# Fused conv, attention and expert block on one core: fewer tap additions on TensorE, small steps moved between the engines in every stage

### What is the reference?

```python
x = x + _L0_conv_ref(_gn(x), ...)        # deformable conv on the group-normalised input
t = _to_tokens(x)
t = t + _L1_attn_ref(_ln_t(t))           # softmax(t t^T) t, no weights
t = t + _L1_ffn_ref(_ln_t(t), ...)       # router, best 2 of 8 experts

def _forward(x, ...):                    # _L0_conv_ref: 8 images of 16x16x32, 8 groups, 3x3 taps
    x_proj = x @ w_in + b_in
    x1 = depthwise_conv3x3(x) + dw_b;  x1 = gelu(layernorm(x1))
    offset = x1 @ w_off + b_off
    mask = softmax((x1 @ w_msk + b_msk).reshape(n, H, W, G, P), axis=-1)
    sampled = _grid_sample_nhwc(img, grids)          # bilinear, at tap place + offset
    out = (sampled * m[..., None]).sum(2)
    return out @ w_out + b_out
```

### What was edited?

Stage by stage, the change does this:

- Group norm: VectorE no longer makes `x_segvar`. PE sums the segments' own variances with a second set of weights (`chan_mean_32`, one more VectorE instruction at the start) right after the means, then the squared deviations into the same bank. Three warm matmuls instead of four stand before the last sum, and the one before the conv is gone. `xnT` is made in two halves, and the conv waits for a half at a time.
- Hats: the lower hats of chunk 2 go from ScalarE to VectorE, behind its last upper hats. GpSimd's masks and iotas for the last stages move behind its two pair additions.
- Taps: rows 0, 1 and 2 have one more piece of products each. PE adds the first piece of row 2 before the coefficients of row 4. At the end VectorE adds `tx` 3 of row 4 to `tx` 2, and PE adds that sum last, 4 instructions fewer; the pairs are threaded between the pieces of row 4.
- ScalarE centres the output weights, makes a second copy of the experts laid out (channel, expert), and takes the reciprocal of the denominators as exp(-ln).
- Experts: images 2 and 6 use that copy, so that VectorE's sum over experts reads 8 neighbours; image 5's gates come before image 2's sum.

```diff
-PIECES = (((0, 2), (2, 5)), ((0, 5),), ((0, 5),), ((0, 5),), ((0, 2), (2, 4), (4, 5)))
+PIECES = (((0, 2), (2, 4), (4, 5)), ((0, 2), (2, 5)), ((0, 2), (2, 5)), ((0, 5),), ((0, 2), (2, 4), (4, 5)))
-WARM = {"start": 5, "group sums": 5, "squares": 4, "normalised": 1, "hats": 30, "layer norm": 2,
+WARM = {"start": 5, "group sums": 5, "squares": 3, "hats": 30, "layer norm": 2,
...
+        expert_by_channel = x_rows[:, 0:NE * C].rearrange("p (c e) -> p c e", e=NE)
...
-        ACT_LOWER = (2, 3)
+        ACT_LOWER = (3,)
+        VECTOR_LOWER = 2
+        GROUP_VAR = 5
+        BY_CHANNEL = (2, 6)
...
# GpSimd: tile_mask, expert_b_bd, priority, coord_x, coord_ky, part_no, pixel_no
# stand behind the two additions of L510, no longer ahead of the hats
...
# TensorE
+            def over_segments(weights, bank, even, odd, first=True, last=True):
+                mean = weights[:, :, :].rearrange("p q c -> p (q c)")
+                pe.matmul(pbank(bank, NI), mean, even, start=first, stop=False, skip_group_check=True)
+                return pe.matmul(pbank(bank, NI), mean, odd, start=False, stop=last, skip_group_check=True)
...
-            over_segments(0, x_stats[:, :, 1], x_stats[:, :, 4]).then_inc(x_mean, 1)
+            over_segments(chan_mean, 0, x_stats[:, :, 1], x_stats[:, :, 4]).then_inc(x_mean, 1)
+            over_segments(chan_mean_32, GROUP_VAR, x_stats[:, :, 2], x_stats[:, :, 5], last=False)
             keep_warm(7, WARM["squares"])
             pe.wait_ge(x_segments, 1)
-            over_segments(64, x_segvar[:, :, 0], x_segvar[:, :, 1]).then_inc(x_var, 1)
+            over_segments(chan_mean, GROUP_VAR, x_devsq[:, :, 0], x_devsq[:, :, 1], first=False).then_inc(x_var, 1)
...
-            keep_warm(7, WARM["normalised"])
-            pe.wait_ge(x_normed, 1)
             for b in range(4):
+                pe.wait_ge(x_normed, 1 + b // 2)
...
             add_weights(3)
+            pe.wait_ge(taps_ready, pieces_ready(2, 0))
+            add_taps(2, range(*PIECES[2][0]))
             add_weights(4)
-            add_row(2)
+            add_row(2, done=1)
             pe.wait_ge(taps_ready, pieces_ready(PAIRED, len(PIECES[PAIRED]) - 1))
             add_taps(PAIRED, (4,))
-            add_row(4)
-            for pair in range(2):
-                pe.wait_ge(taps_paired, pair + 1)
-                ins = add_taps(PAIRED, (2 * pair,), end=(pair == 1))
-            ins.then_inc(taps_used, 1)
+            pe.wait_ge(taps_ready, pieces_ready(4, 0))
+            add_taps(4, (0, 1))
+            pe.wait_ge(taps_paired, 1)
+            add_taps(PAIRED, (0,))
+            pe.wait_ge(taps_ready, pieces_ready(4, 2))
+            add_taps(4, (4,))
+            pe.wait_ge(taps_paired, 2)
+            add_taps(PAIRED, (2,)).then_inc(taps_used, 1)
+            pe.wait_ge(last_paired, 1)
+            add_taps(4, (2,), end=True).then_inc(taps_used, 1)
...
-                                    expert4[q * C:(q + 1) * C, :, :], start=True, stop=True)
+                                    (expert_by_channel if n in BY_CHANNEL else expert4)[q * C:(q + 1) * C, :, :], start=True, stop=True)
...
# ScalarE, behind x_ctok (L970); the lower hats of chunk 2 are gone from its loop
+            for i in range(4):
+                ins = act.activation(tok_q[:, i, :], w_out_bd[:, i, :], ACT.Copy, accum_out=w_mean[:, i:i + 1])
...
+            act.activation(w_mean[:, :], w_mean[:, :], ACT.Copy, scale=-1.0 / C).then_inc(w_mean_ready, 1)
...
+            for i in range(4):
+                ins = act.activation(w_out_c[:, i, :], w_out_bd[:, i, :], ACT.Identity, bias=w_mean[:, i:i + 1])
...
+            act.activation(expert_by_channel[:, :, :], expert4[:, :, :].rearrange("p e c -> p c e"), ACT.Copy).then_inc(expert_turned, 1)
+            act.wait_ge(den_ready, 1)
+            then(act.activation(rden[:, :], den[:, :], ACT.Ln))
+            act.activation(rden[:, :], rden[:, :], ACT.Exp, scale=-1.0).then_inc(rden_ready, 1)
...
# VectorE
-            v.scalar_tensor_tensor(out=x_segvar[:, :, :], in0=x_stats[:, :, 2:6:3], scalar=1.0 / 32, in1=x_devsq[:, :, :],
-                                   op0=ALU.mult, op1=ALU.add).then_inc(x_segments, 1)
+            v.tensor_tensor(x_devsq[:, :, :], x_dev[:, :, :], x_dev[:, :, :], ALU.mult).then_inc(x_segments, 1)
...
-            v.tensor_tensor(xnT[:, :, 1:1 + H, :], xc,
-                            gn_rstd[:, :].unsqueeze(1).unsqueeze(1).to_broadcast([P, 4, H, NI]), ALU.mult).then_inc(x_normed, 1)
+            for half in range(2):
+                b = slice(2 * half, 2 * half + 2)
+                v.tensor_tensor(xnT[:, b, 1:1 + H, :], xc[:, b],
+                                gn_rstd[:, :].unsqueeze(1).unsqueeze(1).to_broadcast([P, 2, H, NI]), ALU.mult).then_inc(x_normed, 1)
...
+            v.wait_ge(abs_ready, VECTOR_LOWER + 1)
+            v.tensor_scalar(hats_of(VECTOR_LOWER, 0), offsets_of(VECTOR_LOWER), -1.0, 0.0, ALU.mult, ALU.max).then_inc(vector_lower_ready, 1)
+            v.wait_ge(vector_lower_ready, 1)
...
             products(4)
-            v.wait_ge(den_ready, 1)
-            v.reciprocal(rden[:, :], den[:, :]).then_inc(rden_ready, 1)
-            v.wait_ge(late_ready, 2)
-            then(v.tensor_reduce(w_mean[:, :], w_out_bd[:, :, :], AX, ALU.add))
-            v.scalar_tensor_tensor(out=w_out_c[:, :, :], in0=bcast(w_mean[:, :], 2, C), scalar=-1.0 / C, in1=w_out_bd[:, :, :],
-                                   op0=ALU.mult, op1=ALU.add).then_inc(w_out_c_ready, 1)
+            v.wait_ge(taps_ready, pieces_ready(TW - 1, 1))
+            pair = taps[:, (TW - 1) % SLOTS, 2, :, 0:NI * pixels_of(TW - 1)[1]]
+            v.tensor_tensor(pair, pair, taps[:, (TW - 1) % SLOTS, 3, :, 0:NI * pixels_of(TW - 1)[1]], ALU.add).then_inc(last_paired, 1)
...
+                if n in BY_CHANNEL:
+                    v.tensor_tensor(gated_by_channel(ga, q, q + 1), pbank(EXPERT[n]).rearrange("p (h c e) -> p h c e", h=HALVES, e=NE),
+                                    bcast(by_image[:, q, :, :], 2, C), ALU.mult).then_inc(gated_ready, 1)
...
-                v.tensor_reduce(moe[:, ga, q, :, :], by_channel, AX, ALU.add).then_inc(vector_summed, 1)
+                v.tensor_reduce(moe[:, ga, q, :, :], gated_by_channel(ga, q, q + 1), AX, ALU.add).then_inc(vector_summed, 1)
...
             gated_experts(4)
+            gated_experts(5)
             sum_experts(2)
-            gated_experts(5)
             sum_experts(3)
```

### Where does the old version spend its time?

How to read it: one execution, slowest core, us unless ns; L and a number is a source line. 1 busy time by engine, 2 the same in 40 slices (tenths; PEclk the granted TensorE clock), 3 DMA queues, 4 the chain that set the end, 5 groups by cost and what they waited for, 6 DMA issues and landing times.

```text
span 82.1 us, 1760 instructions
## 1 busy us (share of the span) xinstructions
PE 70.6 (86%) x655; PEld 58.5 (71%) x655; DVE 54.7 (67%) x103; ACT 42.8 (52%) x141; POOL 48.4 (59%) x78
## 2 busy tenths in 40 slices
PE   1999999999599999899799999997797989999600
PEld 1989879867399988698799989775444767666200
DVE  1141530363996899999997996646235758999950
ACT  0353200499669256969994000365993430299910
POOL 5107089998599699999999997000003500248920
PEclk9999999999999999999999999999999999999555
DMA  0412182004870000000000000000000000000014
GB/s 0 131 43 57 26 168 28 10 8 140 241 198 0 8 4 0 0 0 4 0 0 8 4 0 0 0 0 8 0 0 0 0 0 8 0 0 0 0 33 95
DMA packets 5607, 2.51 MB, mean 31 GB/s; under 512 B 4623, under 2 KB 5135, under 8 KB 5599
## 3 DMA queue, kind: packets, MB, share of 16 engines
q1 hardware_dynamic: 4895, 2.14, 10.8%
q10 hardware_dynamic: 704, 0.26, 1.2%
HBM read 0.95 MB, written 0.26 MB: 15 GB/s over the span
## 4 chain that ended last, share of the span: by engine, by line
PE 26%; DVE 25%; ACT 5%; issue 3%; POOL 2%; POOLq 1%; DVEq 0%
PE ps L654 10%; DVE prod L313 6%; DVE image_all L1144 6%; DVE image_all L1346 4%; PE ps L643 4%; PE ps L775 3%; ACT image_all L1002 3%; POOL image_all L529 2%; PE ps L785 2%; PE ps L793 2%; PE ps L756 1%; DVE prod L1367 1%; PE ps L694 1%; PE ps L718 1%; PE ps L702 1%
## 5 line engine op out<-in xcount | busy, mean ns | idle before, releaser
L538 PE MATMUL ps<-wide_ident 128*128 128x128 f32 x104 | 15.8, 309 | 1.8 <-POOL wide_ident L396 1.8
L538 PEld LDWEIGHTS ps<-wide_ident 128*128 128x128 f32 x104 | 14.3, 218 | 3.2 <-POOL wide_ident L396 1.8
L1144 DVE TENSOR_TENSOR image_all<-ps,images 128x896 f32<-128x896 f32 (+4 forms) x8 | 13.2, 1690 | 0.4 <-PE ps L643 0.4
L654 PE MATMUL ps<-wide_ident,image_all 128*128 128x128 f32 (+2 forms) x92 | 11.2, 275 | 0.9 <-DVE image_all L1144 0.9
L654 PEld LDWEIGHTS ps<-wide_ident,image_all 128*128 128x128 f32 (+2 forms) x92 | 10.0, 139 | 1.6 <-DVE image_all L1144 1.6
L643 PE MATMUL ps<-wide_ident,prod 128*128 128x128 f32 x81 | 9.9, 275 | 0.1
L520 POOL TENSOR_TENSOR prod<-prod,tok 128x256 f32<-128x256 f32 x2 | 1.9, 962 | 12.9 <-DVE prod L1296 12.9
L643 PEld LDWEIGHTS ps<-wide_ident,prod 128*128 128x128 f32 x81 | 8.8, 141 | 0.8 <-DVE prod L313 0.6
L309 POOL TENSOR_TENSOR my<-prob,hat 128x384 f32<-128x384 f32 x8 | 7.9, 1012 | 0.7 <-DVE ps L309 0.7
L313 POOL TENSOR_TENSOR prod<-my,hat 128x1152 f32<-128x1152 f32 x3 | 8.0, 2652 | 0.2
L313 DVE TENSOR_TENSOR prod<-ps,hat 128x1152 f32<-128x1152 f32 x6 | 7.9, 1350 | 0.1
(11 more groups left out here) (199 smaller groups left out, 143.9 us busy)
## 6 DMA issues: line engine op xcount, KB each, us to landing
images<-images SPq DMA_DIRECT2D x2, 300.0 KB, 4.2
images<-images SPq DMA_DIRECT2D x2, 280.0 KB, 3.6
x_tok<-in_x SPq DMA_DIRECT2D x4, 64.0 KB, 3.6
x_rows<-in_x SPq DMA_DIRECT2D x1, 128.0 KB, 2.8
x_rows<-in_x ACTq DMA_DIRECT2D x1, 128.0 KB, 3.2
expert<-in_expert_w SPq DMA_DIRECT2D x4, 32.0 KB
out_dram<-prod SPq DMA_DIRECT2D x2, 64.0 KB, 2.2
out_dram<-prod ACTq DMA_DIRECT2D x2, 64.0 KB, 2.5
```

The costliest lines, as they stand in the source:

```text
L538: pe.matmul(pbank(bank, P), ident, ident, start=True, stop=True)
L654: ins = pe.matmul(ps[0:last, SAMPLED, c * NJ:(c + 1) * NJ], taps[:, ty % SLOTS, tx, c, 0:last], ident, start=(ty == 0 and tx == 0 and c == ...
L1144: v.tensor_tensor(taps[:, ty % SLOTS, t0:t1, :, y0 * NI:y1 * NI], bcast(coef_rows(ty, t0, t1).rearrange("p (t j) -> p t j", j=P)[:, :, y0 ...
```

### How fast was the old version?

| | |
|---|---|
| median of 3 runs | 83.26 us (83.23 to 83.63) |
| the profiled execution's own time | 83.83 us |
| its span, first to last instruction | 82.1 us |
| busy: PE, DVE, ACT, POOL | 70.6, 54.7, 42.8, 48.4 us |

### What was predicted before the run?

No single engine bounds the kernel; each edit is judged by what ends last in its stage. Group norm 0.05, hats -0.02, taps 0.78, experts 0.2 sum to 1.0 us, off the median 83.26: 82.3 us, range 81.8 to 83.0.

### What happened to the run time?

The kernel now needs 1.4% less time.

The changed kernel takes 81.98 us (median of 4 runs, 81.72 to 82.14) against 83.25 (4 runs, 83.05 to 83.63), a ratio of 0.9856 with a 95% interval of 0.9816 to 0.9895: 1.2 us faster, 0.9 to 1.5. The forecast was 82.3, with 81.8 to 83.0 around it. Single runs of several kernels here took 2 to 3 us more than the rest; the comparisons leave them out, and where such a run was profiled, half clock inside the conv accounts for most of it (see `undo_tail`).

The account below looks back on a forecast made before the run.

Parts of the forecast that it names:

- Taps: Tap stage: earlier products (0.26), 4 TensorE instructions fewer (0.47) and small gaps gain 0.78 us, bounds 0.45 and 0.95.
- The wait of row 0: Tap stage: TensorE's 0.37 us wait for row 0's products ends, but only some 0.1 of it is left as gain.
- Experts: End of kernel: 0.74 us off VectorE's sums, but ScalarE and GpSimd end nearly as late, so gain 0.2, bounds 0 and 0.3.
- Hats: Hats stage: VectorE's added 0.74 us instruction fits a 0.88 hole; gain 0, taken as -0.02, bounds -0.1 and 0.
- the sign of being right: Hats: no VectorE idle time above 0.2 us before L309, one of the listed signs that the forecast holds.
- Reciprocal and output weights: ScalarE beside the taps: new steps of 3.5 to 5.2 us, done by 49.2, all hidden as VectorE asks at 50.2.
- Group norm: Stage before the conv: last sum 0.24 us later, mostly won back by xnT's halves; gain 0.05, bounds -0.15 and +0.2.
- stand on the same queue and nearly cancel: Group norm: reason given for taking 0.05 us as the gain of both edits.
- the removed step: Group norm: VectorE's dropped x_segvar (0.17 us) buys 0.06 at most, as TensorE's queue decides.
- Rival 1: VectorE and GpSimd hold each other at xnT (0.6 us lost, 82.9) and perhaps the new addition (0.05); chance 0.27.
- Rival 2: End of taps: the chain GpSimd pair, VectorE pair, TensorE ends later than thought; gain 0.5, time 82.8, chance 0.12.
- Rival 3: TensorE falls to half clock in the conv after an idle gap, up to 3.8 us more; 84.2 and up, chance 0.04.

Follow-up runs that it names:

- undo_tail: Changed kernel with the experts as before: no turned copy for images 2 and 6, image 5's gates behind image 2's sum; 82.51 us, ratio 0.9865.
- undo_norm: Changed kernel with the group norm stage as before (x_segvar on VectorE, 4 + 1 warm matmuls, xnT in one instruction); 82.09 us, ratio 0.9869.
- after_again: The changed kernel run once more, unedited; 82.06 us, ratio 0.987.
- add_alone: Changed kernel with GpSimd's second pair addition started only behind VectorE's addition; 83.07 us, one run.
- warm_back: Changed kernel with the one warm matmul back between the bias and the conv; 82.08 us, ratio 0.9855, two of 8 runs at 84.1 and 84.2.
- no_vector_pair: Changed kernel without VectorE's addition of row 4's column shifts 2 and 3, TensorE adding both; four runs 85.01, 84.78, 85.07, 82.11 us.

### Why was the prediction right, step by step?

**Taps: right in mechanism, 0.65 and not 0.78.** `products(3)` started 16.70 behind the first weights (42.36 - 25.66), forecast 43.64 - 26.91 = 16.73. The products of row 4 ended at 47.52, and on the clock of before (+1.25) that is 48.77, forecast 48.82. The wait of row 0 moved to row 2's coefficients (0.36), as VectorE's weights come no earlier; I had left 0.1 gained there. What was mis-sized is TensorE's end: the last 24 instructions start where I said (46.05 + 1.25 = 47.30, forecast 47.35) but take 3.05 where I had 2.8 + 0.07. My 24 x 0.117 = 2.8 came out right by luck, 24 x 0.11 and the fixed end of 0.16. The wait didn't: the weight loads stand still 0.25 us for the third piece (they reach it at 47.33, it is there at 47.52), and I allowed 0.07 because I counted by the matmuls, ahead of which the loads run.

**Experts: 0.22, forecast 0.20.** It went as told: two sums at 0.68 and not 1.03 are 0.7 off VectorE, and a new wait of 0.27 for ScalarE's image 7, ahead of the last sum, is the largest part of what is given back.

**Hats: -0.04, forecast -0.02.** VectorE's instruction fitted the hole; what is left of the hole is 0.25 (L313 in the changed kernel), a little over the 0.2 that I had set as the sign of being right.

**Reciprocal and output weights: hidden, as forecast.** ScalarE's new steps ran from 42.66 to 46.19, 3.5 us (forecast 3.5 to 5.2), and were done long before 49.14.

**Group norm: 0.07 to 0.36, forecast 0.05.** The step that failed is that both edits "stand on the same queue and nearly cancel". I had the last sum 0.24 later and 0.29 won back behind it. With a slow start it was so, but for one term: the sum starts 0.21 later (4.08 behind `bn_stats` in `undo_tail`, 3.87 before) and 0.37 is won back. Of these, the halves of `xnT` give the 0.27 that I counted (the conv starts 0.57 behind `xnT` and not 0.84), and 0.10 comes from the weight load that now runs ahead, which I hadn't counted. With a fast start the sum comes only 0.06 later than in `undo_norm` (2.92 and 2.86), since there it waits for an `x_segvar` that GpSimd holds; and 0.42 is won back, as GpSimd holds the old `xnT` too (0.79 and not 0.69). I had put the removed step at 0.06 at most, from a profile in which it met no one.

**The sum.** At equal pace 0.65 + 0.22 - 0.04 + (0.07 to 0.36) = 0.9 to 1.2, forecast 1.0, measured 1.2 (0.9 to 1.5) and 1.1 by `after_again`. The number is in part luck: the taps brought 0.13 less than forecast and group norm up to 0.3 more. The span of the changed profile, 80.0, was forecast at 81.1, and the conv at 11.1 to 11.2 where it started at 9.90: most of the difference is the pace of the warm work (1.12 us for the ten), of which medians 1.3 apart can hold little. The profile of before was a long one, 83.83 against a median of 83.26; taking the difference off the median and not off the profile was what kept the forecast near.

**The rivals.** Rival 1 (VectorE held by GpSimd) is shown for the new addition and cost nothing there: the held addition ended at 48.31, and TensorE's last four matmuls started at 48.50. At `xnT` the changed profile doesn't show it, as L429 started 1.5 us behind. But nine of the 12 profiles with `xnT` in halves do: a half takes 0.42 alone, and there one of the two takes 0.53 to 0.66, with GpSimd's L429 or L431 in progress. In most the second half is the held one, and the conv starts 0.57 behind `xnT` as ever. In `add_alone` it is the first (VectorE's line with ns min/median/max):

```profile
L1135 DVE TENSOR_TENSOR xnT<-x_cent,gn_rstd x2: 410/481/552, 9.1 to 9.6; 128x256 f32<-128x256 f32 x2
...
8.98 0.70 POOL L429 TENSOR_SCALAR proj_b<-proj_b_raw 128x144 f32<-128x144 f32 x1 [1.17 <-DMA proj_b_raw<-in_b_msk]
...
9.83 3.82 PE L584 MATMUL ps<-conv_w,xnT 128*128 128x160 f32 x24 [0.29 <-DVE xnT L1135]
```

The first half, started at 9.13, ends with GpSimd's instruction at 9.68, and the conv starts 0.70 behind `xnT`: 0.13 lost, where the rival had 0.6. Its mechanism was real at `xnT`, and its price was too high, since it had the half wait for GpSimd's end and only then begin. The Trainium skill, page "SBUF — State Buffer", section "Summary: rules for kernel authors", says that the later of two such instructions fully blocks until the first finishes. The held addition agrees with that, with a constant end behind GpSimd's; the half of `xnT` (held 0.13 with 0.55 of GpSimd's left) doesn't, nor does L1189 beside L514. Rival 2 (late end of the taps) didn't come. Rival 3 (half clock in the conv) exists, seen in profiles of other kernels; I had tied it to an idle gap, and `warm_back` showed it without one.

### What stays open

All three profiles with half clock in the conv and full warm work (`undo_tail`, `no_vector_pair`, `warm_back`) have slow warm instructions, 2.32 to 2.50 us for the ten; but the profile of before has 2.50 too, with a conv of 3.82. So a late rise of the pace goes with it and doesn't suffice. Whether the new group norm makes such long runs likelier isn't settled: none of 10 runs of the changed kernel was one, while its variants had single ones and `no_vector_pair` three of four; the kernel before had two of 40 in the three series beside them. All kernels with the new group norm and the five warm matmuls ahead of its sums together had eight of 52, those with the old one two of 50, which leans to yes, but three of the eight are one kernel's.

Why VectorE's pair addition ends 0.48 behind GpSimd's instruction, a held half of `xnT` only 0.00 to 0.13 behind it, and L1189 well before it, isn't shown.

### What carries over to other kernels?

Compare two profiles stage by stage before comparing their spans, and check a stretch that the change didn't touch: here ten unchanged instructions held 1.1 of the 2.1 us. In a queue-bound stretch count the instructions, but price them from a difference of two counts, since an average holds the fixed end, and take waits at the weight loads, which run ahead of the matmuls. A short step on VectorE that is free in one profile can be a wait in the next, if GpSimd's start beside it hangs on something else. An engine freed at a place where nobody waits for it is still worth something if the next piece of work moves into that place, as the pair addition did where the reciprocal had stood.

### What did the runs show of the hardware?

TensorE's pace in the first microseconds differs between runs whose instructions up to there are the same, and the granted clock in the profile doesn't show it. In the kernel before, the windows view gives 1.00 for both of these stretches, with 5 instructions a microsecond in the one and 11 in the other:

```profile
2.00:4.00 2.00, 2.00 (x10) 1.98 (x10) 0.45 (x3) 0.58 (x1) 0.44 (x4) 1.00 0.45 134
...
8.00:9.00 1.00, 1.00 (x11) 1.00 (x10) 0.57 (x5) 0.00 (x0) 0.00 (x0) 1.00 0.11 28
```

The Trainium skill, page "TensorE: Matmul & The Clock Gate", section "Part 1: The HAM clock gate (the "warmup" mystery)", says that the array starts slow, that activity releases it, and that the moment differs from run to run of one kernel. The ten warm instructions agree: 1.38, 1.40, 1.42, 1.69, 2.13, 2.32 and 2.50 us in the profiles here.

A weight load whose matmul waits for nothing runs ahead (8.06 for a matmul at 8.17), and one behind a semaphore that isn't there yet starts with its matmul (8.03 for both): 0.1 us, twice as much as the forecast for the whole stage.

A VectorE instruction with two inputs in SBUF takes longer beside GpSimd, and the profile books the hold as VectorE's busy time, with no idle time to see: 0.86 to 0.93 for 0.60 (pair addition), 0.33 for 0.17 (`x_segvar`), 0.53 to 0.66 for 0.42 (a half of `xnT`).
